# A local attention loop: one affine step on another engine, two additions moved, three groups of matmuls reordered

### What is the reference?

```python
def attn_layer(x, Wqkv, qs, ksc, Wo):
    q, k, v = jnp.split(x @ Wqkv, 3, -1)
    q = l2norm(q) * qs
    k = l2norm(k) * ksc
    q = q * cos * scale + rotate_half(q) * sin * scale
    k = k * cos * inv + rotate_half(k) * sin * inv
    out = local_attention(q, k, v)          # softmax over 64 keys per window of 32
    return out @ Wo

def ffn_layer(x, g, bln, W1, b1, W2, b2):
    mu = x.mean(-1, keepdims=True)
    var = ((x - mu) ** 2).mean(-1, keepdims=True)
    xn = (x - mu) / jnp.sqrt(var + 1e-05) * g + bln
    a, gate = jnp.split(xn @ W1 + b1, 2, -1)
    return a * jax.nn.gelu(gate, approximate=False) @ W2 + b2

for i in range(DEPTH):                      # DEPTH = 6
    x = attn_layer(shift_tokens(x), ...) + x
    x = ffn_layer(shift_tokens(x), ...) + x
```

### What does the change do?

On ScalarE the layer norm's affine step (g, b) is a new first instruction of the turn, in place of VectorE's third one; its semaphore counts move with it. On VectorE the closing addition of the feed-forward comes ahead of the softmax sum, the clamp of the norms ahead of the layer norm's subtraction, and the attention's addition behind the scaling of queries and keys. On TensorE `means` is split in two, with the sums ahead of the mean; the value projection's first half comes ahead of the spreading of the norms (`back`), its second half behind it, and the output projection behind that.

```diff
-    def means(i):
+    def sums(i):
         if live(i, 0):
             has(pe, k, a, s.p_rot, i, 1, 2)
-        if live(i, 3):
-            has(pe, k, a, s.f_staged, i - 3)
-            has(pe, k, a, s.f_lc, i - 4)
-            m = nc.tensor.matmul(at(1, 0, 128), k.m.mean, t.lx[:, :], start=True, stop=True)
         if live(i, 4):
...
-        m.then_inc(s.p_sums, 1)
+        m.then_inc(s.p_sums, 1 if live(i, 3) else 2)
+
+    def mean(i):
+        has(pe, k, a, s.f_staged, i)
+        has(pe, k, a, s.f_lc, i - 1)
+        nc.tensor.matmul(at(1, 0, 128), k.m.mean, t.lx[:, :], start=True, stop=True).then_inc(s.p_sums, 1)
...
     def up(i):
-        has(pe, k, a, s.f_own, i, 3, 3)
+        has(pe, k, a, s.f_gelu, i, 1, 4)
...
-        for h in range(2):
-            m = nc.tensor.matmul(bank(k, 4 + h), t.xv[:, :], w.v[:, CH * h:CH * h + CH], start=True, stop=True)
-        m.then_inc(s.p_vmm, 1)
+        nc.tensor.matmul(bank(k, 4), t.xv[:, :], w.v[:, 0:CH], start=True, stop=True)
+
+    def project_rest(i):
+        nc.tensor.matmul(bank(k, 5), t.xv[:, :], w.v[:, CH:2 * CH], start=True, stop=True).then_inc(s.p_vmm, 1)
...
     def back(i):
         has(pe, k, a, s.p_inv, i, 2, 2)
+        if live(i, 3):
+            has(pe, k, a, s.f_lc, i - 3)
...
             values(i - 2)
-        if live(i, 0) or live(i, 3) or live(i, 4):
-            means(i)
+        if live(i, 0) or live(i, 4):
+            sums(i)
+        if live(i, 3):
+            mean(i - 3)
+        if live(i, 1):
+            hold(pe, k, s.w_vo, ((i - 1) // (B * TILES)) * 32 + (a.m * DEPTH * 32 + 16))
+            project(i - 1)
+        if live(i, 0):
+            back(i)
+        if live(i, 1):
+            project_rest(i - 1)
         if live(i, 2):
             for_layer(pe, k, a, s.w_vo, i - 2, 32)
             output(i - 2)
-        if live(i, 0):
-            back(i)
-        if live(i, 1):
-            hold(pe, k, s.w_vo, ((i - 1) // (B * TILES)) * 32 + (a.m * DEPTH * 32 + 16))
-            project(i - 1)
...
     def body(i):
+        if live(i, 5):
+            for_layer(act, k, a, s.w_gb, i - 5, 16)
+            has(act, k, a, s.f_up, i - 6, 2, 2)
+            has(act, k, a, s.f_own, i - 5, 2, 2)
+            nc.scalar.activation(t.fx[:, :], t.lm[:, :], ACT.Identity, bias=f.b, scale=f.g).then_inc(s.f_gelu, 1)
...
             nc.vector.tensor_tensor(t.lm[:, :], t.lm[:, :], t.sd[:, :], ALU.mult).then_inc(s.f_own, 1)
-            for_layer(dve, k, a, s.w_gb, i - 5, 16)
-            has(dve, k, a, s.f_own, i - 5, 2, 3)
-            nc.vector.tensor_scalar(t.fx[:, :], t.lm[:, :], f.g, f.b, ALU.mult, ALU.add).then_inc(s.f_own, 1)
+        if live(i, 6):
+            has(dve, k, a, s.f_down, i - 6)
+            y = k.b.y[:, ds(place(i - 6), 128)]
+            nc.vector.scalar_tensor_tensor(y, k.ps[:, BANK * 7 + 384:BANK * 8], f.b2, y, ALU.add, ALU.add
+                                           ).then_inc(s.f_done, 1)
         if live(i, 2):
             has(dve, k, a, s.p_exp, i - 2)
...
-        if live(i, 6):
-            has(dve, k, a, s.f_down, i - 6)
-            y = k.b.y[:, ds(place(i - 6), 128)]
-            nc.vector.scalar_tensor_tensor(y, k.ps[:, BANK * 7 + 384:BANK * 8], f.b2, y, ALU.add, ALU.add
-                                           ).then_inc(s.f_done, 1)
...
             turned(i, 1)
+        if live(i, 0):
+            in_round(dve, k, a, s.p_sums, i, 1, 2)
+            nc.vector.tensor_scalar(t.inv[:, :], k.ps[:, 0:128], 1e-24, None, ALU.max).then_inc(s.p_inv, 1)
         if live(i, 3):
-            in_round(dve, k, a, s.p_sums, i)
+            in_round(dve, k, a, s.p_sums, i, 2, 2)
             has(dve, k, a, s.f_sq, i - 4, 2, 2)
             nc.vector.tensor_tensor(t.lc[:, :], t.lx[:, :], k.ps[:, BANK:BANK + 128], ALU.subtract).then_inc(s.f_lc, 1)
         if live(i, 0):
-            in_round(dve, k, a, s.p_sums, i)
-            nc.vector.tensor_scalar(t.inv[:, :], k.ps[:, 0:128], 1e-24, None, ALU.max).then_inc(s.p_inv, 1)
             has(dve, k, a, s.p_roots, i)
             nc.vector.reciprocal(t.inv[:, :], t.inv[:, :]).then_inc(s.p_inv, 1)
-        if live(i, 2):
-            has(dve, k, a, s.p_wo, i - 2)
-            y = k.b.y[:, ds(place(i - 2), 128)]
-            nc.vector.tensor_tensor(y, k.ps[:, BANK * 6 + 384:BANK * 7], y, ALU.add).then_inc(s.p_done, 1)
         if live(i, 0):
...
             m.then_inc(s.p_normed, 1)
+        if live(i, 2):
+            has(dve, k, a, s.p_wo, i - 2)
+            y = k.b.y[:, ds(place(i - 2), 128)]
+            nc.vector.tensor_tensor(y, k.ps[:, BANK * 6 + 384:BANK * 7], y, ALU.add).then_inc(s.p_done, 1)
```

More of the change, by code:

```diff
@@ L502, in blocks_sync @@
         if layer[5]:
-            has(sp, k, a, s.f_own, i - 5, 3, 3)
+            has(sp, k, a, s.f_gelu, i - 5, 1, 4)
             load_norm(layer[5])
@@ L768, in body @@
     def body(i):
+        if live(i, 5):
[3 more added lines that the diff above has]
+            nc.scalar.activation(t.fx[:, :], t.lm[:, :], ACT.Identity, bias=f.b, scale=f.g).then_inc(s.f_gelu, 1)
         if live(i, 4):
-            has(act, k, a, s.f_own, i - 5, 3, 3)
+            has(act, k, a, s.f_gelu, i - 5, 1, 4)
             nc.scalar.copy(t.lm[:, :], t.lc[:, :]).then_inc(s.f_sq, 1)
@@ L794, in body @@
         if live(i, 4):
-            in_round(act, k, a, s.p_sums, i)
+            in_round(act, k, a, s.p_sums, i, 1, 2)
             nc.scalar.activation(t.sd[:, :], k.ps[:, 128:256], ACT.Sqrt, bias=k.eps).then_inc(s.f_sd, 1)
@@ L833, in body @@
             has(dve, k, a, s.f_sq, i - 5, 2, 2)
-            has(dve, k, a, s.f_own, i - 5, 1, 3)
+            has(dve, k, a, s.f_own, i - 5, 1, 2)
             nc.vector.tensor_tensor(t.lm[:, :], t.lm[:, :], t.sd[:, :], ALU.mult).then_inc(s.f_own, 1)
-            for_layer(dve, k, a, s.w_gb, i - 5, 16)
-            has(dve, k, a, s.f_own, i - 5, 2, 3)
-            nc.vector.tensor_scalar(t.fx[:, :], t.lm[:, :], f.g, f.b, ALU.mult, ALU.add).then_inc(s.f_own, 1)
+        if live(i, 6):
[3 more added lines that the diff above has]
+                                           ).then_inc(s.f_done, 1)
         if live(i, 2):
@@ L864, in body @@
             for c, (o, n) in enumerate(FCH):
-                has(dve, k, a, s.f_gelu, i - 5, c + 1, 3)
+                has(dve, k, a, s.f_gelu, i - 5, c + 2, 4)
                 cols = slice(128 * c, 128 * c + 128)
```

### What does the profiler show before the change?

The page is one execution under the profiler, slowest core; times in us unless marked ns, Lnnn a source line. Parts: engine busy times, 40 slices in busy tenths (PEclk is TensorE's granted clock), DMA queues, the critical chain, the costliest instruction groups (busy, mean ns, idle before and its releaser), DMA issues.

```text
span 8636.7 us, 325788 instructions
## 1 busy us (share of the span) xinstructions
PE 6862.5 (79%) x136808; PEld 4917.2 (57%) x136808; DVE 5105.0 (59%) x7585; ACT 3168.4 (37%) x5325; POOL 2213.1 (26%) x2176
## 2 busy tenths in 40 slices
PE   7978888888886657888888886776766788788876
PEld 3436777777772226777777774555544344444434
DVE  6766888888883446888888884222231444444431
ACT  5744555555552014555555552000011133222221
POOL 0014555555550324555555551000000000000000
PEclk8988999999997768999999996656566777777786
DMA  0010111111100010111101100000001000000001
GB/s 15 1 37 23 37 34 30 37 31 32 38 26 22 0 34 23 37 31 32 36 27 37 36 27 13 0 0 0 0 10 39 5 1 1 1 1 1 1 11 43
DMA packets 152405, 174.84 MB, mean 20 GB/s; under 512 B 115312, under 2 KB 115312, under 8 KB 151152
## 3 DMA queue, kind: packets, MB, share of 16 engines
q1 hardware_dynamic: 152176, 171.53, 7.7%
HBM read 69.75 MB, written 1.05 MB: 8 GB/s over the span
## 4 chain that ended last, share of the span: by engine, by line
PE 59%; DVE 22%; issue 11%; ACT 3%; DVEq 2%; POOL 1%; DMA 1%; POOLq 0%; ACTq 0%; SPq 0%
PE ps L645 8%; PE ps L664 6%; PE ps L699 4%; PE ps L1295 4%; PE ps L1578 3%; PE ps L1608 3%; DVE p_kn L892 3%; DVE p_st L841 2%; PE ps L685 2%; DVE p_inv L880 2%; DVE p_sd L832 2%; PE ps L718 2%; PE ps L1627 2%; PE ps L1090 1%; PE ps L1963 1%
## 5 line engine op out<-in xcount | busy, mean ns | idle before, releaser
L645 PE MATMUL ps<-p_xs,b_wa 128*128 128x128 f32 x6144 | 749.5, 282 | 31.8 <-POOL p_xs L578 17.9
L645 PEld LDWEIGHTS ps<-p_xs,b_wa 128*128 128x128 f32 x6144 | 733.9, 199 | 34.9 <-issue 34.9
L1669 ACT ACTIVATE g_pr<-ps 128x512 f32<-128x512 f32 x704 | 366.6, 601 | 838.3 <-PE ps L1608 769.0
L766 ACT ACTIVATE p_sq<-ps 128x512 f32<-128x512 f32 x768 | 459.6, 598 | 447.1 <-PE ps L645 447.1
L625 PE MATMUL ps<-p_kn,p_qn 32*32 32x64 f32 x49152 | 548.0, 227 | 63.5 <-issue 45.4
L699 PE MATMUL ps<-p_fx,b_wf 128*128 128x128 f32 (+1 forms) x2304 | 328.0, 296 | 338.4 <-DVE b_y L847 287.6
L938 POOL COPY g_ws<-g_w 128x384 f32 x16 | 8.1, 509 | 2285.0 <-DVE resid L1409 2283.5
L625 PEld LDWEIGHTS ps<-p_kn,p_qn 32*32 32x32 f32 x49152 | 515.6, 103 | 105.8 <-issue 103.5
L595 POOL TENSOR_TENSOR p_qr<-p_a,p_b 128x1024 f32<-128x1024 f32 x192 | 455.6, 2373 | 453.8 <-DVE p_b L823 453.8
L823 DVE SCALAR_TENSOR_TENSOR p_a<-ps,b_scale,b_rot 128x512 f32<-128x512 f32 x768 | 536.4, 738 | 34.1 <-ACT p_sq L766 34.1
L1390 DVE RECIPROCAL g_rec<-ps 128x1024 f32<-128x1024 f32 x32 | 209.9, 6558 | 572.1 <-PE ps L1371 572.1
(11 more groups left out here) (334 smaller groups left out, 14424.9 us busy)
## 6 DMA issues: line engine op xcount, KB each, us to landing
p_vs<-p_v SPq DMA_DIRECT2D x192, 384.0 KB, 3.3
b_wa<-in_watt SPq DMA_DIRECT2D x48, 512.0 KB, 4.4
p_vs<-p_v SPq DMA_DIRECT2D x192, 128.0 KB, 2.2
m_w<-in_wexp SPq DMA_DIRECT2D x32, 578.0 KB, 4.5
b_wf<-in_wffn SPq DMA_DIRECT2D x12, 533.0 KB, 4.1
b_rot<-in_rot SPq DMA_DIRECT2D x4, 1024.0 KB, 7.2
b_rot<-in_band SPq DMA_DIRECT2D x4, 512.0 KB, 5.1
c_gather<-in_gather SPq DMA_DIRECT2D x1, 2048.0 KB, 11.4
```

The lines of the kernel that those rows point to most:

```text
L645: m = nc.tensor.matmul(at(2 * side + h, 128 * u, 128), w.qk[:, col:col + 128], t.xs[:, :], start=True, stop=True)
L766: nc.scalar.activation(t.sq[side][:, CH * h:CH * h + CH], bank(k, 2 * side + h), ACT.Square).then_inc(s.p_sq, 1)
L1669: nc.scalar.activation(k.g.pr[n % 8][:, :], bank(k, n % GH), ACT.Exp).then_inc(s.g_exp, 1)
```

### What were the times without the change?

| what | value |
|---|---|
| time, median of 3 runs (lowest, highest) | 8639.14 us (8627.54, 8641.02) |
| the profiled execution's own time | 8638.5 us |
| its span | 8636.7 us |
| busy in the whole span: PE, DVE, ACT, POOL | 79%, 59%, 37%, 26% |
| busy in 1000 us of the second stage B (4000 to 5000): PE, DVE, ACT, POOL | 866.7, 816.4, 536.9, 508.3 us |
| granted TensorE clock there | 0.99 |
| DMA share there | 0.14 |

### What was predicted before the run?

VectorE's ring was taken to bound each turn: 20.45 - 1.02 - 0.42 - 0.21 + 0.49 + 0.35 = 19.64 us, taken as 19.7. Saving 0.75 us in 192 turns, 144 us, gave 8495 us, range 8440 to 8565.

### Did it help?

The kernel now needs 1.2% more time.

| | median us | lowest to highest |
|---|---|---|
| before | 8639.22 | 8627.54 to 8641.02 |
| after | 8742.38 | 8736.01 to 8749.43 |

The ratio is 1.0123, interval 1.0105 to 1.0140: 103 us slower, where 144 us faster was forecast. The profiled execution of after took 8749.43 us.

What follows compares the result with a forecast made beforehand.

Steps and rivals of the forecast that it cites:

- bring the masking 0.42 us nearer: On VectorE, masking comes earlier by the affine step's length, 0.35 us, and a gap: 0.42 us a turn.
- the up projection would no longer wait for the feed-forward's addition: On TensorE, this 1.65 us wait goes: the addition ends about 1.3 us earlier, so up projection starts when scores end.
- the raw projections would then wait for the masking: On TensorE, raw projections still need VectorE's masking, which comes only 0.42 us earlier.
- The end of the output projection: On TensorE, behind the spreading and half the value projection, it should end some 0.35 us after VectorE's key scaling.
- the price of the addition in its new place: On VectorE behind the key scaling: 0.29 us addition, 0.2 gap, and 0.35 waiting for the output projection.
- what closing the wait for the norm sums pays: VectorE's 1.02 us wait after the rotary products closes; 0.21 of centring leaves the clamp's path; table load perhaps 0.05 late.
- TensorE's own order: TensorE's sequence of scores to 9.3, up, raw, values, sums to about 19.1 us fits just under VectorE's ring.
- the forecast turn of 19.7 us: One local attention turn on VectorE's ring, 19.64 us, taken as 19.7 for a late table load; 20.45 before.
- The way to the other side: Output projection delays scores 1.1 us; if TensorE waits for masking, turns grow half a microsecond: 8735 us; slower overall 0.07.
- The first half of that way: On TensorE, the output projection ahead of the scores delays them by 1.1 us.

### Why was the prediction wrong?

**What slowed the kernel.** The output projection was put behind the spreading of the norms and half of the value projection, and the attention's addition, which waits for it, behind the key scaling. There the addition holds up VectorE, which everything else of the next turn waits for. From the end of the key scaling to the layer norm's reciprocal, its next operation but for the addition, VectorE lost 1.46 us a turn (0.85 idle ahead of the addition, 0.29 addition, 0.32 until the reciprocal starts), where it lost nothing before. With the output projection, the value projection and the addition put back and all else as in the changed kernel, the kernel took 8498.06 us instead of 8742.38, and 8642.05 before. The three were put back together; how the loss divides among them is known only as far as two runs with one move each show, which are told below.

**The steps that held.** The forecast said that moving the affine step to ScalarE and the feed-forward's addition to the front would bring the masking 0.42 us nearer; the masking started 3.85 us behind the layer norm's reciprocal instead of 4.33, 0.48 sooner, and these two parts alone gave 8549.23 us, a ratio of 0.989. It said that the up projection would no longer wait for the feed-forward's addition (1.65 us before) and that the raw projections would then wait for the masking; both show, though the up projection still starts 0.89 us behind the scores. The end of the output projection was put 0.35 us behind that of the key scaling and was 4549.46 + 1.80 = 4551.26 against 4550.92, 0.34 behind.

**The step that failed: the price of the addition in its new place.** The forecast charged 0.35 us for the wait, 0.29 for the addition and 0.20 for one gap, 0.84 in all. The wait to the end of the matmuls was right, but two gaps came with it: the addition started 0.51 us after those matmuls, and the reciprocal 0.32 us after the addition. That makes 0.34 + 0.51 + 0.29 + 0.32 = 1.46 us, and 1.54 against the kernel before, where the reciprocal's record starts at 4504.97 and the key scaling's ends at 4505.05. The forecast read VectorE as working without a gap from the key scaling on; in the kernel before it pauses there four times, for 0.15, 0.35, 0.18 and 0.15 us, and the addition in its new place brought two more such pauses. With the second half of the value projection put ahead of the spreading, so that the output projection ends earlier, the wait closed, the turn fell by 0.86 us and the kernel to 8581.15 us.

**The second term that was mis-sized: what closing the wait for the norm sums pays.** The forecast took off the whole wait, 1.02 us, and the subtraction's 0.21 in front of the clamp, and allowed 0.05 for ScalarE being late with the root's function table. The rows of VectorE and ScalarE, first of the kernel before (key scaling, layer norm's reciprocal, masking, table load for the root, root, norms' reciprocal), then of the changed one:

```profile
4503.84 1.21 DVE L892 TENSOR_TENSOR p_kn<-p_kr,ps 128x1024 f32<-128x1024 f32 x1
4504.97 0.94 DVE L832 RECIPROCAL p_sd<-p_sd 128x128 f32<-128x128 f32 x1
...
4509.30 1.23 DVE L852 SCALAR_TENSOR_TENSOR p_pa<-ps,b_band 128x1024 f32<-128x1024 f32 x1 [0.18 <-issue]
...
4518.80 1.28 ACT L793 ACT_TABLE_LOAD   x1
4520.55 0.31 ACT L793 ACTIVATE p_inv<-p_inv 128x128 f32<-128x128 f32 x1 [0.47 <-DVE p_inv L878]
...
4521.01 0.95 DVE L880 RECIPROCAL p_inv<-p_inv 128x128 f32<-128x128 f32 x1 [0.49 <-ACT p_inv L793]
```

```profile
4565.68 1.28 ACT L806 ACT_TABLE_LOAD   x1
4566.97 0.31 ACT L806 ACTIVATE p_inv<-p_inv 128x128 f32<-128x128 f32 x1
...
4567.42 0.95 DVE L891 RECIPROCAL p_inv<-p_inv 128x128 f32<-128x128 f32 x1 [0.25 <-ACT p_inv L806]
```

The stretch from the start of the masking to the norms' reciprocal in the next turn fell only from 4521.01 - 4509.30 = 11.71 us to 4567.42 - 4556.23 = 11.19, by 0.52. Its other way, over the raw projections and ScalarE (last square, table load for the exponential, the exponential, the copy of P.V, table load for the root), was as long as before: from the start of the masking to the end of the last table load 4520.08 - 4509.30 = 10.78 us before, 4566.96 - 4556.23 = 10.73 after. Before, ScalarE then still waited 0.47 us for the clamp, and this slack was all that could be gained there. The clamp itself also still came 0.30 us later than the rotary products allowed.

Each table load takes 1.283 us, and those for the exponential and the root start 0.02 us after the end of the operation ahead of them, so a switch costs 1.3 us of this chain. The Trainium skill, "ScalarE: Activation LUTs", section "What ACT_TABLE_LOAD costs", gives about 1283 ns for the load and 2.66 us for a whole switch. The trace agrees on the load and not on the whole switch.

**Another step that failed: TensorE's own order.** The forecast counted about 19.1 us of a turn for TensorE's work up to the norm sums and concluded that it fits just under VectorE's. With the attention's addition moved two operations later, where it waits for nothing, that work ended 4570.53 - 4550.08 = 20.45 us behind the clamp. Most of the difference is two pauses that the count does not name, 0.86 us ahead of the up projection and 0.41 ahead of P.V. The turn was then 20.63 us and the kernel took 8660.32: from the spreading of the norms to P.V TensorE is the chain, and from there ScalarE's copy, table load and root and the norms' reciprocal lead to the next spreading. So with this order on TensorE the forecast turn of 19.7 us was out of reach even without the wait and the addition behind the key scaling.

**A small one.** The spreading started 0.44 us after the norms' reciprocal instead of 0.29: 0.15 us more. The change gives the spreading one more semaphore to wait for ahead of its matmuls; that this is the reason was not tried by itself.

**The sum.** 1.54 + 0.15 - 0.48 - 0.52 = 0.69 us a turn, and 20.45 + 0.69 = 21.14 was measured. The forecast had 0.84 - 0.42 - 1.23 + 0.05 = -0.76. Over 192 turns 0.69 us make 132 us and not 103. At the layer boundaries the excess of a turn fell from 5.0 to 2.8 us (one of 25.49 us against one of 23.91), which over ten boundaries gives back some 22 us; the turns in which the pipeline fills gave back more, and smaller differences of the other turns took some of it again. The excess did not fall because the closing addition of the feed-forward comes earlier: with that addition and the affine step alone a boundary turn took 25.93 us (from the norms' reciprocal at 4566.45 to that at 4592.38) where an ordinary one took 19.89, and with the three moves put back 25.74 (4519.50 to 4545.24) against 19.60, an excess of 6.0 and 6.1 us. It fell only where the output projection stands behind the spreading and at least half of the value projection ahead of it; why was not found out.

**The way to the other side.** The forecast named half a microsecond a turn as the price of the output projection ahead of the scores, and 8735 us. The time came out near it, but by another mechanism, so that nearness is luck. The first half of that way holds: the scores ended 9.4 us behind the clamp instead of 8.2, and TensorE does wait for the masking. But the scores end 1.7 us before the masking starts, so they are not what it waits for; the masking is late because VectorE is. TensorE's own run, with its 20.63 us, is the limit right behind the first.

### What carries over to other kernels?

An instruction that fits into an engine's wait costs nothing there; moved behind that engine's last long operation it costs its length, the gap behind it and the whole wait for its input. When a wait is to be closed, follow each of its ways back to the point where they part: only the slack of the second longest can be gained, here about half a microsecond where 1.23 looked open. And a change of several moves should be priced by the ring that each closes: two of these moves gave 1.1% when alone, three others cost 2.9% (1.0123 against 0.9835). The pauses between operations belong into such a sum: here VectorE's two around the moved addition took 0.83 us where the forecast had 0.20, and TensorE's two took 1.27.

### What did the runs show of the hardware?

A VectorE operation whose address is computed at run time can start late even when nothing that the profile shows is outstanding. Ahead of the feed-forward's addition stand 0.32 us of issue in the changed kernel, behind an operation of 0.29 us, and 0.35 in the kernel before, behind one of 0.25. It is not the address alone. The layer norm's reciprocal, whose address is fixed and which opens the body of the loop, started 0.32 us behind the attention's addition of 0.29 us. Behind the key scaling of 1.21 us there was no such pause: with both halves of the value projection ahead of the spreading the attention's addition, with its address computed at run time too, started at its end (4557.61 + 1.21 = 4558.82). That the long operation covers the work of preparing the next is inferred from this, not tested. When the input comes from TensorE just in time, 0.51 us passed between the end of the output projection's matmuls and the start of the attention's addition.

The affine step takes 494 ns on ScalarE, as an Identity activation with a column each for scale and bias, and took 346 ns on VectorE. By the Trainium skill, "ScalarE: Activation LUTs", section "What ACT_TABLE_LOAD costs", an activation with immediate scale and bias takes 186 ns and 0.833 ns a column, and each column operand adds about 93 ns: an estimate of 479 ns for 128 columns with two of them. The 494 of this trace is close to it. The affine step brought no table load: there are three in a turn as before, 75 for each of the three functions in 75 turns. The Trainium skill, "ScalarE: Activation LUTs", section "Table sets: the hidden batching unit", lists identity among the cheap functions that every set has. The trace agrees.

TensorE started the up projection 0.86 to 0.89 us behind the scores when nothing that the profile shows was still outstanding, in the changed kernel and in all four experiments; the semaphores that are waited for there are five. What of it each of them costs was not measured.
